# Large reads of stacked keys and queries issued from ScalarE's DMA queue in place of SyncE's

## What was changed

The functions `read0` and `read1` take the engine as an argument. In the main loop the three reads of layer 0 (batches 1 to 3, four DMAs each) and the eight of layer 1 (two DMAs each) leave the loop of SP and go into the loop of ACT, at the same slot numbers, behind the exponential and whatever else ACT does in that slot up to the projections. The waits go with them. The first reads of batch 0 stay on SP.

```diff
+READ_AT = 8
...
-        first[0, b] = max((b - 1) * BATCH_SLOTS + LB if b > 1 else 0, write_at(SPLIT["q0", b]) + 8)
+        first[0, b] = max((b - 1) * BATCH_SLOTS + LB if b > 1 else 0, write_at(SPLIT["q0", b]) + READ_AT)
...
-        first[1, n] = max(used * UNIT_SLOTS + LB if used else 0, made + 8 + 2 * u)
+        first[1, n] = max(used * UNIT_SLOTS + LB if used else 0, made + READ_AT + 2 * u)
...
+        def read0(eng, b, u0, u1, s):
+
+            written(eng, ("k0", b), ("q0", b))
+            if b > 1:
+                eng.wait_ge(s_tf, (b - 1) * NU[0] * STEPS * BANKS)
+            elif b == 0:
+                eng.wait_ge(s_dinit, 1)
+                eng.wait_ge(s_pinit, 3)
+            for half in range(HALVES):
+                r, g = half_rows(half, H_ROWS), half * UG
+                eng.dma_start(keys0(b)[r, u0:u1, :], kd[0][b, :, g + u0:g + u1, :]).then_inc(s, 16)
+                if not (b == 0 and u0 == 0):
+                    eng.dma_start(queries0(b)[r, u0 * GH:u1 * GH, :],
+                                 qd[0][b, :, (g + u0) * GH:(g + u1) * GH, :]).then_inc(s, 16)
+
+        def read1(eng, n):
+
+            _, b, u = UNITS[n]
+            if n == L1_FIRST:
+                eng.wait_ge(s_rows, 64)
+            written(eng, (f"k1_{u}", b), ("q1", b))
+            c = n - L1_FIRST
+            if c >= CS:
+                eng.wait_ge(s_tf, (n - CS + 1) * STEPS * BANKS)
+            elif c >= 2:
+                eng.wait_ge(s_tf, (B - 2 + c - 1) * BATCH_SLOTS)
+            s, R = s_st1[slot1(n)], MASK_ROW + 1
+            eng.dma_start(keys1(n)[0:R], kd[1][b:b + 1, 0:R, u * UH:(u + 1) * UH, :]
+                         .rearrange("o r h t -> (o r) h t")).then_inc(s, 16)
+            eng.dma_start(queries1(n)[0:R], qd[1][b:b + 1, 0:R, u * UH:(u + 1) * UH, :]
+                         .rearrange("o r h t -> (o r) h t")).then_inc(s, 16)
...
-                for b in range(1, B):
-                    if READS[0, b] == k:
-                        read0(b, 0, UG, s_st0[b % 2])
-                for n in range(L1_FIRST, len(UNITS)):
-                    if READS[1, n] == k:
-                        read1(n)
...
                 for n, b in ops_at(t - FULL_AT) if t >= FULL_AT else ():
                     if (n, b) in SPLIT:
                         project(n, b, False)
+                for b in range(1, B):
+                    if READS[0, b] == t:
+                        read0(act, b, 0, UG, s_st0[b % 2])
+                for n in range(L1_FIRST, len(UNITS)):
+                    if READS[1, n] == t:
+                        read1(act, n)
```

More of the change, by code:

```diff
@@ L619, in write @@
                 write_pairs(sp, i, range(PAIRS))
[L621 to L651, removed]
             def max_rows(n):
@@ L694, in _ @@
             write_pairs(sp, 0, LOW[0])
-            read0(0, 0, 1, s_stu)
-            read0(0, 1, UG, s_st0[0])
+            read0(sp, 0, 0, 1, s_stu)
+            read0(sp, 0, 1, UG, s_st0[0])
             load(2, wk1, Wk1.rearrange("(c p) n -> p c n", p=P))
```

## The program it belongs to

```python
# layer 0 (grouped heads)
scores = jnp.einsum('bkgld,bksd->bkgls', q, k) * scale
scores = scores + encoder_attention_mask[:, :, None, :, :]
attn = jax.nn.softmax(scores, axis=-1)
out = jnp.einsum('bkgls,bksd->bkgld', attn, v)
...
x = out @ Wo + bo + hidden_state          # then a layer norm
...
# layer 1
x = layer_norm(hidden_states, ln1_w, ln1_b)
scores = jnp.einsum('bhqd,bhkd->bhqk', q, k) * scale
scores = jnp.where(mask, scores, mask_value)
attn = jax.nn.softmax(scores, axis=-1)
out = jnp.einsum('bhqk,bhkd->bhqd', attn, v)
...
y = jax.nn.gelu(y @ fc_w + fc_b, approximate=True)
y = y @ proj_w + proj_b
return residual + y
```

## Where the time went without the edit

| | before |
|---|---|
| median of 3 runs | 495.34 us (494.43 to 495.98) |
| the profiled execution, its own time | 498.61 us |
| span of the profiled execution | 496.8 us |
| busy: PE, DVE, ACT, POOL | 89%, 65%, 61%, 27% of the span |
| DMA queue of SP (q1) | 33,052 packets, 39.95 MB, 28.9% of 16 engines |
| DMA queue of ACT (q10) | 2,200 packets, 1.33 MB, 0.9% |
| chain that ended last, by engine | PE 68%, ACT 10%, DVE 10%, issue 5%, DMA 5% |
| PE waits for DMA after the start | 1.0 us (`mrows`), 0.6 us (`stack<-qd`) |

### Profiler output for the unedited kernel

How to read it: one execution, slowest core, us unless ns; L and a number is a source line. 1 busy time by engine, 2 the same in 40 slices (tenths; PEclk the granted TensorE clock), 3 DMA queues, 4 the chain that set the end, 5 groups by cost and what they waited for, 6 DMA issues and landing times.

```text
span 496.8 us, 7499 instructions
## 1 busy us (share of the span) xinstructions
PE 444.3 (89%) x2687; PEld 204.6 (41%) x2687; DVE 324.8 (65%) x594; ACT 302.9 (61%) x591; POOL 132.1 (27%) x217
## 2 busy tenths in 40 slices
PE   5689898999988999899999998989899979798887
PEld 4324232233322233232232333445355646466665
DVE  5567768777797779868677766776769566314300
ACT  2113476778774786777676658667668558766031
POOL 6205530325354326322225412412210110100100
PEclk9878899999997999999899999999999999999789
DMA  6881266126221251532502228432031200000000
GB/s 229 233 244 37 83 158 141 55 57 132 80 86 34 64 97 37 149 102 65 156 9 86 64 76 265 150 91 79 7 101 35 79 12 1 3 21 1 0 21 22
DMA packets 35290, 41.78 MB, mean 84 GB/s; under 512 B 4016, under 2 KB 30356, under 8 KB 34164
## 3 DMA queue, kind: packets, MB, share of 16 engines
q1 hardware_dynamic: 33052, 39.95, 28.9%
q10 hardware_dynamic: 2200, 1.33, 0.9%
HBM read 25.38 MB, written 15.60 MB: 82 GB/s over the span
## 4 chain that ended last, share of the span: by engine, by line
PE 68%; ACT 10%; DVE 10%; issue 5%; DMA 5%; SPq 1%; ACTq 0%; DVEq 0%
PE sc L1135 12%; PE outp L1187 9%; PE st L1155 6%; PE misc L1218 5%; PE outp L1190 5%; PE misc L1292 5%; PE misc L1300 5%; DVE mx L872 5%; PE st L1161 4%; ACT pt L1001 4%; PE misc L1211 3%; PE misc L1240 3%; PE misc L1205 3%; PE misc L1265 3%; DMA wk<-in_Wk 2%
## 5 line engine op out<-in xcount | busy, mean ns | idle before, releaser
L872 DVE TENSOR_REDUCE mx<-sc 128x1 f32<-128x512 f32 x384 | 246.7, 685 | 102.9 <-PE sc L1135 102.6
L1001 ACT ACTIVATE pt<-st 128x512 f32<-128x512 f32 x256 | 146.5, 601 | 73.7 <-PE st L1155 72.7
L1001 ACT ACTIVATE pt<-st,kmcol 128x512 f32<-128x512 f32 x128 | 86.2, 691 | 49.3 <-PE st L1161 48.7
L1135 PE MATMUL sc<-stack 48*128 48x512 bf16 (+1 forms) x320 | 106.3, 396 | 5.5 <-DVE mx L872 4.8
L1155 PE MATMUL st<-stack 51*128 51x512 bf16 x256 | 89.0, 392 | 5.5 <-ACT pt L1001 4.3
L1187 PE MATMUL outp<-pt,vs 128*9 128x512 f32 x512 | 69.2, 613 | 0.0
L1135 PEld LDWEIGHTS sc<-stack 48*128 48x128 bf16 (+1 forms) x320 | 22.5, 95 | 81.4 <-DVE mx L872 62.1
L786 POOL CAST mparts<-mx 128x16 bf16<-128x16 f32 x24 | 5.1, 214 | 180.2 <-DVE mx L872 179.8
L1218 PE MATMUL misc<-cxT,wk 128*128 128x256 f32 x96 | 31.6, 457 | 6.4 <-DMA wk<-in_Wk 6.4
L1292 PE MATMUL misc<-fT,wmlp 128*128 128x256 f32 x128 | 33.1, 397 | 3.8 <-ACT fT L1053 3.8
L1190 PE MATMUL outp<-pt,vs 128*17 128x256 f32 x512 | 35.3, 390 | 0.0
(11 more groups left out here) (93 smaller groups left out, 492.8 us busy)
## 6 DMA issues: line engine op xcount, KB each, us to landing
kd<-parts SPq DMA_DIRECT2D x48, 128.0 KB
qd<-parts SPq DMA_DIRECT2D x45, 128.0 KB
ks<-kd SPq DMA_DIRECT2D x4, 800.0 KB
stack<-kd SPq DMA_DIRECT2D x4, 800.0 KB
stack<-qd SPq DMA_DIRECT2D x6, 384.0 KB, 7.0
cxT<-in_ctxT SPq DMA_DIRECT2D x4, 512.0 KB, 4.6
wmlp<-in_mask SPq DMA_DIRECT2D x1, 2048.0 KB, 8.3
qs<-qd SPq DMA_DIRECT2D x4, 400.0 KB
```

The lines of the kernel that those rows point to most:

```text
L872: dve.tensor_reduce(mx[:, n % 2, c:c + 1], sc[k % SR][:], AX.X, ALU.max, negate=True).then_inc(s_sr, 1)
L1001: act.activation(pt[:, s % 3, j, :], stb[k % TR][:], ACT.Exp, bias=bias).then_inc(s_ex, 1)
L1135: ins = pe.matmul(sc[k % SR][:], left, right, start=True, stop=not more)
```

## Timing with the edit

Slower: a run takes 3.8% more time than it did.

The kernel after the change takes 514.13 us in the median (511.36 to 514.58, four runs), beside 494.88 us (494.16 to 495.98) for the kernel before: a ratio of 1.0375, 95% interval 1.0333 to 1.0418, or 19.2 us more. The profiled execution took 513.88 us, its span is 512.1 us. That is far above the forecast of 499.2 us and its range.

What follows compares the result with a forecast made beforehand. Bound: TensorE, VectorE and ScalarE in lockstep, halted when ScalarE's issues exceed its slack. Reads 2.8 us (ceiling 4.6) plus last read 1.1 us, nothing back from SyncE: about 3.9 us more, 499.2 us, range 496.2 to 503.0.

Steps and rivals of the forecast that it cites:

- The loop in lockstep: Main loop: a ScalarE halt longer than its idle time in a slot halts TensorE, VectorE and ScalarE.
- Layer-0 reads at about 1.0 us each: Three layer-0 reads on ScalarE: four issues take 1.74 us, slot slack is 0.73 us, so each costs about 1.0 us.
- Layer-1 reads nearly free: Eight layer-1 reads: two issues, 0.77 us, cost 0.04 us each, some 0.2 us where other ScalarE work fills the slot.
- strongest counter: If ScalarE's queue issues during the running exponential (0.69 us), layer-1 reads hide, layer-0 reads fit in slack: about 495.8 us.
- The writes should have landed by ScalarE's turn: Writes that a read awaits have landed, as ScalarE trails SyncE by a microsecond or more in most slots.
- The last read later by 1.1 us: Last layer-1 read, already late by 0.60 us, is issued 1.1 us later behind the exponential, delaying everything after: +1.1 us.

## Afterwards

### Why the forecast of 499.2 us was wrong: three reads collided, and the slack was not the price

The measured change was +19.2 us, the forecast +3.9 us. The main cause: three of the eleven reads, that of batch 1 of layer 0 and those of units 17 and 18 of layer 1, stand at places where moving them to ACT turned a free issue into a halt of TensorE. Taken from the start of VectorE's reduction in each slot, after less before (the slot times), they lost 6.6, 4.6 and 4.9 us: 16 us together. With these three collisions taken apart (SP's constant rows put off by 16 slots, the reads of units 17 and 18 moved 3 and 13 slots later) and all eleven reads still on ACT, the kernel took 498.66 us, a ratio of 1.0101 (1.0062 to 1.014) in place of 1.0375. The steps of the argument in turn:

**The loop in lockstep: right.** The forecast said that a halt of ScalarE beyond its slack halts TensorE and VectorE too. At the first layer-0 read ScalarE stood still for 4.59 us, TensorE for 3.42 us, VectorE for 3.76 us.

**Layer-0 reads at about 1.0 us each, by 1.74 us of issue less 0.73 us of slack: mis-sized.** They cost 6.6, 3.1 and 1.1 us. With these three reads alone on ACT the kernel took 505.25 us, a ratio of 1.0233 (1.0179 to 1.0287). The length of the issue was right where ACT issued alone (four issues from 115.80 to 117.53 us for batch 2), and the third read came out as reckoned. The first did not: SP, freed of the read, ran ahead and issued its constant rows in the same microseconds, and single issues on the two queues grew to 2.96 and 2.77 us. With SP's constant rows put off, the same issue took 0.45 us and the read cost 1.6 us. Two issues at once are not enough for this: beside SP's issue of maxima rows the issues of the reads of units 17 and 23 took 0.28 to 0.37 us. The Trainium skill (DMA: Bandwidth & Descriptors, section on queues, rings and completion order) says that SP and ACT each own one ring on each of the same 16 engines, "not a DMA engine or descriptor generator of their own"; the 2.96 us beside 0.45 us agrees with it, though no run here tells which shared part it was.

**A halt costs more than its length: left out of the forecast.** After the halt at the first read the granted clock fell from 1.00 to 0.52 in the next 6 us, after the one at unit 18 to 0.61 over 10 us, and with the second read it was 0.80 in the 4 us behind its issue. That is TensorE at 1.2 GHz for part of the time, while it works through what had piled up. At unit 18 the slot times lost 2.1 us in the halt itself and 2.8 us more in the stretch behind it. With units 17 and 18 alone on ACT ScalarE's halt at unit 18 was as long (2.52 us beside 2.45), the clock behind it was 0.83 over 10 us in place of 0.61, and 2.6 us were lost in place of 4.9. The second layer-0 read cost 3.1 us with the clock at 0.80 behind it, and 1.9 us with the three layer-0 reads alone on ACT, where the clock stayed at 1.00. That fits, but no run set the clock by itself, and why this read still cost more than the 1.0 us of the forecast stays open.

**Layer-1 reads nearly free, as slack covers their 0.77 us of issue: right in size for six of eight, for another reason.** With those six alone on ACT the kernel took 492.3 us, a ratio of 0.9978 (0.9943 to 1.0012). The forecast had the reason only in its strongest counter: ACT's queue does issue while the exponential is still running (issue at 219.59 us, exponential from 219.45 us for 0.60 us). It did not follow that to its end, which is the next point.

**The order against the maxima rows: not seen.** Because ACT's queue runs ahead of ACT's engine, the read of unit 17 left before the copy that makes the maxima rows, and the 12 KB of rows left 0.6 us behind 1.2 MB. TensorE, which came to them 3.6 us after their issue, waited 3.53 us more; 4.6 us were lost. At the reads of units 22 and 23 the order was the same, but TensorE came to the rows over 8 us after their issue and did not wait. With this read and that of unit 18 alone on ACT the wait was 3.74 us, and the kernel took 502.39 us, a ratio of 1.0171 (1.0116 to 1.0225). When SP alone issued that read ahead of the rows, with no second queue at work, TensorE still waited 2.88 us, and 5.2 us of slot time were lost. SP's single queue had kept an order that the program needed and nowhere states.

**"The writes should have landed by ScalarE's turn": wrong for unit 18.** The forecast took from most slots that ACT trails SP. SP waited 3.6 us for the same writes to land before the change and nothing came of it, since no engine of the loop was waiting for SP then. ACT came to the read at about 245.8 us, the writes landed at about 247.5 us, and the halt cost 4.9 us. This wait could have been read from the trace before: the exponential of that slot ended at 233.5 us, and SP's read left at 235.18 us, 1.7 us later, as in the kernel after. A wait of an idle engine becomes the price when it moves to a busy one.

**The last read later by 1.1 us: the other way.** It was issued earlier in relation to its slot, ahead of the maxima rows' issue on SP, and TensorE's 0.60 us wait vanished: 0.8 us gained.

### What to carry to other kernels

A DMA moved from an idle queue to a busy engine's takes its waits along: list for each one the semaphore that it waited for last and where the new engine stands at that time, not the mean slack. Then list what the old queue ordered: small transfers that gate the loop must be issued clearly ahead of large reads, whatever queue either is on. Here 2.2 us from start to start was enough. Rows issued beside or behind the read came too late where TensorE came to them 3.6 to 4.5 us after their issue; where it came 8 us after, the same order cost nothing. An average cost per issue is no guide: six reads were free, three cost 16 us.

### What the runs showed of the hardware

- A DMA issue of a read on ACT's queue took 2.96 us while SP issued its constant rows, and 0.45 us when these were put off. Beside SP's issue of maxima rows an issue of a read took 0.28 to 0.37 us.
- ACT's queue issues a DMA while an earlier activation is running and ahead of one that stands before it in the program: issue at 219.59 us, the earlier-standing copy at 219.94 us. Program order on ACT doesn't order the DMA behind the data of the copy.
- Behind halts of TensorE of 3.42 us (first read) and 2.45 us (read of unit 18) the granted clock was 0.52 over 6 us and 0.61 over 10 us. With only the reads of units 17 and 18 moved, it was 0.83 over 10 us behind a halt of ScalarE of 2.52 us.
